# Merged bias of the first feed-forward layer computed before the weight merging, gates taken straight from PSUM, filling products left out

**Trace summary.** One profiled execution on the slowest core, in us unless ns is written; L12 is line 12 of the kernel. 1 busy time (PEld: TensorE's weight loads), 2 busy tenths in 40 slices (PEclk: granted clock), 3 DMA queues, 4 the chain that ended last, 5 costly groups with the idle time before them and its releaser, 6 DMA issues.

```text
span 211.6 us, 7823 instructions
## 1 busy us (share of the span) xinstructions
PE 176.7 (84%) x3432; PEld 121.3 (57%) x3432; DVE 134.4 (64%) x247; ACT 120.6 (57%) x223; POOL 55.5 (26%) x80
## 2 busy tenths in 40 slices
PE   0797999999999999898899999999999999980000
PEld 0233444466668765544788888888877777760000
DVE  2594146466999899784596666666664444489750
ACT  2131365387794523588475777777763333356991
POOL 2001681584278546000000000000070000037740
PEclk9999999999999999999999999999999999997555
DMA  6999994222200000000013121213000000000112
GB/s 203 384 392 386 375 300 110 83 84 64 59 6 3 5 3 3 6 0 0 3 31 86 55 64 46 71 37 81 5 5 3 3 3 3 3 3 0 39 47 69
DMA packets 9265, 16.51 MB, mean 78 GB/s; under 512 B 1598, under 2 KB 4350, under 8 KB 8720
## 3 DMA queue, kind: packets, MB, share of 16 engines
q1 hardware_dynamic: 9232, 16.02, 23.8%
HBM read 15.20 MB, written 0.82 MB: 76 GB/s over the span
## 4 chain that ended last, share of the span: by engine, by line
PE 62%; DVE 14%; ACT 11%; SPq 4%; DMA 4%; issue 3%; ACTq 0%
PE PS L1387 16%; DVE arena L382 8%; PE PS L1078 8%; PE PS L1409 7%; PE PS L1128 5%; ACT t L769 5%; PE PS L1246 4%; PE PS L1399 4%; PE PS L1172 4%; DMA arena<-windows 4%; PE PS L1187 3%; SPq L403 2%; PE PS L1146 2%; SPq L398 2%; PE PS L1098 2%
## 5 line engine op out<-in xcount | busy, mean ns | idle before, releaser
L382 DVE COPY arena<-PS 128x1024 f32<-128x1024 f32 x32 | 39.0, 1224 | 32.4 <-PE PS L1387 32.4
L381 ACT ACTIVATE arena<-PS 128x1024 f32<-128x1024 f32 x32 | 32.7, 1024 | 21.0 <-PE PS L1387 20.9
L1387 PE MATMUL PS<-gates,wrow 32*128 32x128 f32 x1024 | 37.2, 282 | 1.7 <-DVE arena L382 0.7
L1387 PEld LDWEIGHTS PS<-gates,wrow 32*128 32x128 f32 x1024 | 31.4, 186 | 7.8 <-DVE arena L382 5.3
L1078 PE MATMUL PS<-arena,hid 128*128 128x512 f32 (+1 forms) x64 | 27.3, 564 | 7.7 <-ACT hid L560 6.2
L1078 PEld LDWEIGHTS PS<-arena,hid 128*128 128x128 f32 x64 | 11.4, 205 | 21.7 <-issue 15.7
L539 POOL TENSOR_TENSOR t<-t,lnaff 128x2048 f32<-128x2048 f32 x1 | 4.6, 4568 | 71.2 <-PE PS L1399 71.2
L1433 PE MATMUL PS<-arena,hid 128*32 128x128 f32 x512 | 17.3, 276 | 0.0
L1409 PE MATMUL PS<-arena,t 128*32 128x128 f32 x512 | 17.3, 276 | 0.0
L769 ACT ACTIVATE t<-t,nms,rsl 128x128 f32<-128x128 f32 x32 | 13.4, 480 | 2.4 <-DVE nms L1048 2.4
L734 ACT ACTIVATE hid<-hid 128x400 f32<-128x400 f32 x16 | 8.5, 537 | 10.7 <-DVE hid L1005 10.7
(11 more groups left out here) (133 smaller groups left out, 302.5 us busy)
## 6 DMA issues: line engine op xcount, KB each, us to landing
arena<-windows SPq DMA_DIRECT2D x24, 256.0 KB, 8.2
wrow<-ffn_weights SPq DMA_DIRECT2D x32, 128.0 KB
hid<-conv_filter SPq DMA_DIRECT2D x8, 320.0 KB, 6.3
wrow<-ffn_weights SPq DMA_DIRECT2D x64, 8.0 KB
cst<-consts SPq DMA_DIRECT2D x1, 840.0 KB, 11.6
out<-t SPq DMA_DIRECT2D x16, 50.0 KB
cst<-consts SPq DMA_DIRECT2D x1, 322.0 KB, 9.3
arena<-windows SPq DMA_DIRECT2D x4, 64.0 KB, 8.7
```

What stands on the lines that cost most here:

```text
L381: return eng.activation(dst, PS[:, b:b + 2, :], ACT.Copy)
L382: return eng.tensor_copy(dst, PS[:, b:b + 2, :])
L1387: mm = pe.matmul(PS[:, merge_bank(n) + r, :].rearrange("p (b k j) -> p k b j", k=4, j=NJ)[:, k], wrow[32 * r:32 * r + 32, w], gates[32 * r ...
```

**Starting point.**

| | us |
|---|---|
| median of three runs (lowest to highest) | 214.38 (212.93 to 216.39) |
| the profiled execution, its own time | 213.37 |
| its span, from the first to the last instruction | 211.6 |
| TensorE busy (matmuls) in the span | 176.7 (84%) |
| VectorE, ScalarE, GpSimd busy | 134.4, 120.6, 55.5 |
| mean granted TensorE clock, as a share of 2.4 GHz | 0.956 |

**Reference program.**

```python
gh = relu(einsum('bsd,hd->bsh', x, gfc1_w) + gfc1_b)
g = (einsum('bsh,eh->bse', gh, gfc2_w) + gfc2_b).mean(axis=1)   # 8 gates per image
W1m = W1 + einsum('be,efd->bfd', g, tv_W1)                      # one 512 x 128 matrix per image
b1m = b1 + g @ tv_b1                                            # one bias of 512 per image
W2m = W2 + einsum('be,edf->bdf', g, tv_W2)
b2m = b2 + g @ tv_b2
h = relu(einsum('bsd,bfd->bsf', x, W1m) + b1m[:, None, :])
out = einsum('bsf,bdf->bsd', h, W2m) + b2m[:, None, :]
```

**Modification.**

- The five filling products at L1370 are gone, and `keep_clock` with them.
- `gates` no longer comes from `gate1`: both of its halves read the gate sums in PS bank 1, with a factor and a summand for each slice from a small new tile `rowg`, which VectorE makes earlier, between `x2_scale(1)` and `x2_scale(2)`. The wait between `gate1` and `gates` is gone.
- The four products of the merged bias stand ahead of the first merge. Chunk c has its weights in partitions 32 c to 32 c + 17 of a new tile `b1w`, takes its gates from the same partitions of `gate1`, and writes bank 4 + c: four row tiles, four banks. They wait for `gate1`, for the row loads and for the last take-out of banks 6 and 7 (`x2t_ready`, for which merge 1 waited before).
- VectorE's copy of `b1m` follows the gates, and merge 1, the first to write banks 4 to 7, waits for it.
- `b1w` is loaded by eight transfers of its own, in SyncE's queue right behind `tvb`, which loses its first 512 columns.

```diff
-        tvb = sb("tvb", F + D, KR)
+        tvb = sb("tvb", D, KR)
+        b1w = sb("b1w", P)
+        rowg = sb("rowg", 2 * NJ)
...
             for r in range(NR):
                 sp.dma_start(rowc[32 * r:32 * r + KR, :], cst_d[G0:G0 + KR, a:b]).then_inc(rows_loaded, 16)
-            a, b = COL["tvb1"][0], COL["tvb2"][1]
+            a, b = COL["tvb2"]
             sp.dma_start(tvb[0:RE, :], cst_d[0:RE, a:b]).then_inc(rows_loaded, 16)
             sp.dma_start(tvb[RE:KR, :], cst_d[RB:RB + NJ, a:b]).then_inc(rows_loaded, 16)
+            for c in range(NC):
+                a = COL["tvb1"][0] + c * P
+                sp.dma_start(b1w[32 * c:32 * c + RE, :], cst_d[0:RE, a:a + P]).then_inc(rows_loaded, 16)
+                sp.dma_start(b1w[32 * c + RE:32 * c + KR, :], cst_d[RB:RB + NJ, a:a + P]).then_inc(rows_loaded, 16)
...
             x2_scale(1)
+            dve.wait_ge(rows_loaded, 16 * (NR + 2 + 2 * NC))
+            dve.tensor_scalar(rowg[:, 0:NJ], rowc[:, 1:1 + NJ], 1.0 / NS, None, ALU.mult).then_inc(rowg_ready, 1)
+            dve.tensor_scalar(rowg[:, NJ:], rowc[:, 1:1 + NJ], rowc[:, 0:1], None, ALU.mult).then_inc(rowg_ready, 1)
             x2_scale(2)
             x2_scale(3)
             gate_sum(1)
             gate_sum(2)
             gate_sum(3)
+            dve.wait_ge(rowg_ready, 2)
             dve.wait_ge(gfc2_done, 1)
-            dve.wait_ge(rows_loaded, 16 * (NR + 2))
             dve.tensor_scalar(gate1, PS[:, 1, 0:NI], 1.0 / NS, rowc[:, 0:1], ALU.mult, ALU.add).then_inc(gate1_done, 1)
-            dve.wait_ge(gate1_done, 1)
             for j in range(NJ):
-                dve.tensor_scalar(gates[:, :].rearrange("p (b j) -> p j b", j=NJ)[:, j], gate1, rowc[:, 1 + j:2 + j], None,
-                                  ALU.mult).then_inc(gates_ready, 1)
+                dve.tensor_scalar(gates[:, :].rearrange("p (b j) -> p j b", j=NJ)[:, j], PS[:, 1, 0:NI], rowg[:, j:j + 1],
+                                  rowg[:, NJ + j:NJ + j + 1], ALU.mult, ALU.add).then_inc(gates_ready, 1)
+            dve.wait_ge(b1_done, 1)
+            dve.tensor_copy(b1m, PS[:, 4:8, 0:NI]).then_inc(b1_ready, 1)
...
                     i = NQ * (cc - 1) + q
-                    if i == 0:
-                        dve.wait_ge(b1_done, 1)
-                        dve.tensor_copy(b1m, PS[:, 6, 0:NC * NI].rearrange("p (c b) -> p c b", c=NC)).then_inc(b1_ready, 1)
                     if i == 1:
                         dve.wait_ge(b1_ready, 1)
...
             mm.then_inc(gfc2_done, 1)
-            keep_clock(5, 2)
+            pe.wait_ge(gate1_done, 1)
+            pe.wait_ge(rows_loaded, 16 * (NR + 2 + 2 * NC))
+            pe.wait_ge(x2t_ready, NQ)
+            for c in range(NC):
+                f = slice(32 * c, 32 * c + KR)
+                mm = pe.matmul(PS[:, 4 + c, 0:NI], b1w[f, :], gate1[f, :], start=True, stop=True)
+            mm.then_inc(b1_done, 1)
             pe.wait_ge(gates_ready, NJ)
...
                 if n == 1:
-                    pe.wait_ge(x2t_ready, NQ)
+                    pe.wait_ge(b1_ready, 1)
...
                 if i >= 2:
                     pe.wait_ge(biased, i - 1)
-                elif i == 0:
-                    pe.wait_ge(b1_ready, 1)
...
-                    if (cc, q) == (1, 0):
-
-                        for c in range(NC):
-                            mm = pe.matmul(PS[:, 6, c * NI:(c + 1) * NI], tvb[:, c * P:(c + 1) * P], gate1[0:KR], start=True, stop=True)
-                        mm.then_inc(b1_done, 1)
```

More of the change, by code:

```diff
@@ L319, in build @@
         gates_ready = sem("gates_ready")
+        rowg_ready = sem("rowg_ready")
         b1_done = sem("b1_done")
@@ L1238, in x2_turn @@
                 mm.then_inc(x2_turned, 1)
-            def keep_clock(n, bank):
-                for _ in range(n):
-                    pe.matmul(PS[:, bank, 0:P], ident, ident, start=True, stop=True)
             def keep_long(n, bank):
@@ L1429, in apply2 @@
                 pe.matmul(PS[:, 4 + q, c * D:(c + 1) * D], gtok[:, im:im + 4, :].rearrange("p b q -> p (b q)"),
-                          tvb[:, F:F + D].rearrange("p (j s) -> p s j", j=NJ), start=(c == 0), stop=False, skip_group_check=True)
+                          tvb[:, :].rearrange("p (j s) -> p s j", j=NJ), start=(c == 0), stop=False, skip_group_check=True)
                 for b in range(QI):
```

**Effect.** The kernel now needs 0.5% less time.

The changed kernel takes 212.12 us, the median of 20 runs (211.11 to 213.46), against 213.24 for the kernel before (20 runs, 212.46 to 216.39). The ratio is 0.995 with a 95% interval of 0.9934 to 0.9966, so the change is worth 1.1 us (0.7 to 1.4), half a per cent. The profiled execution after took 212.49 with a span of 210.7.

A forecast was written before the change was run, and what follows sets the result against it. The first layer's merging was taken as bound by TensorE, its start alternating with VectorE's take-outs. Gains of 0.5 at the first merge and 0.6 at merge 5 make 1.1: 213.9 - 1.1 = 212.8 us, range 211.3 to 215.3.

The forecast's parts named there:

- Fillers and first merge: Start of the merging: without the fillers' tail the first merge starts at about 103.07 instead of 103.57, gaining 0.5 us.
- Gates: VectorE ahead of the first merge: PSUM makes each gate 0.03 us dearer, the dropped wait pays; ready at 103.03.
- gates later from PSUM: Rival at the gates: strictly in sequence, ready at 103.25; gain 0.27 there, 0.87 in all, 213.0 us; chance 0.18.
- Bias products: TensorE ahead of the first merge: eight passes on four row tiles take 0.28 plus some 0.1 us, through at 103.03.
- The rival that they run one after another: Bias products ahead of the first merge: row tiles don't help, passes take 1.01; gain 0.45, 213.45 us; chance 0.12.
- Copy, merge 1 and loads: VectorE's copy ends near 103.55, before merge 1's turn at 104.2; loads up to 2.4 us later are covered; no cost.
- Merge 5: After the fifth merge: of 1.01 us taken off TensorE, 0.32 idle and 0.1 standstill come back; 0.6 remain.
- Sum: Whole kernel: 0.5 + 0.6 = 1.1 us; everything from merge 5 to the last store moves up by that.
- The signs: Profile checks: gate products' end to first merge 0.8 us, bias products 0.3 to 0.45, merge 5's wait 0.3, clock 1.00.
- The clock rival: Behind the gates, without fillers: clock falls to 1.2 GHz for five merges; 4.8 us slower, 218.7 us; chance 0.03.

The follow-up runs named there:

- gates_sbuf: Changed kernel with the two gates made from gate1 in SBUF again, without rowg and its wait; ratios to the kernel before 0.9922 and, run again, 0.9968.
- after_again: The changed kernel once more, no edit; ratio to the kernel before 0.9932.
- before_again: The kernel before once more, no edit, for its clock; first merge 1.67 us and merge 5 9.89 us after the last gate sum's end.
- one_row_tile: Changed kernel with all four bias products on one row tile, same place ahead of the first merge; ratio to the kernel before 0.9999.
- before_third: The kernel before, profiled a third time, no edit; first merge 1.68 us and merge 5 9.89 us after the last gate sum's end.
- one_row_tile_2: Second run of the changed kernel with all four bias products on one row tile; ratio to the kernel before 1.0013.

**Why the prediction was right, step by step.**

*Fillers and first merge.* The forecast was 0.5; the change shows 0.34 there, and fillers out alone 0.45. The mechanism stands: the fillers' tail was all that held the first merge. The term was too large in the change because of the gates.

*Gates.* This is the term that was mis-sized. The forecast had them ready 0.70 after `gate1`'s start; they took 0.79, and `gate1` came 0.07 later for the extra wait on `rowg`, a cost that the sum did not have. Together that is the 0.16 by which the gain at the first merge fell short. I had priced the PSUM source at 0.03 from `gate1` itself; the gates' own form is dearer by 0.334 - 0.253 = 0.08, though two scalars instead of one may have a share in that. The Trainium skill's fixed parts (page "VectorE: DVE Perf Modes", section on the TRN2 errata) differ by 62 cycles, which at the 0.96 GHz of the same table is, as an estimate, 0.065 us; the prediction rounded that up to 0.1. With its 0.08 the trace is nearer to that than to my 0.03. The rival "gates later from PSUM" put them 0.92 after `gate1`'s start and the gain at the first merge at 0.27; the truth lies between it and the forecast, at the first merge nearer to the rival. gates_sbuf shows that the direct gates, with their wait, lose 0.11.

*Bias products.* Forecast 0.28 plus about 0.1, measured 0.45 from a standstill and 0.38 in a stream; on one row tile 1.10. The rival that they run one after another is refuted. The weight loads show the difference: on one row tile the starts of the eight are spread over some 0.8 us, on four over 0.1. What the page "TensorE: Matmul & The Clock Gate" of the Trainium skill says in its part on packing small matmuls, that a weight load overlaps running products only on another row group, fits both.

*Copy, merge 1 and loads.* Costless, as forecast: the copy ended 0.8 ahead of the first merge's end. The first `wrow` load was issued at 27.13 instead of 25.76 us, and no load stands in the chain behind the gates.

*Merge 5.* Forecast: an idle of 0.32, and 1.3 from the fifth merge's end to merge 5. Measured 0.33, and 111.17 - 109.87 = 1.30. So of the 1.01 taken off TensorE some 0.6 remained.

*Sum.* Forecast 1.19 at merge 5's start and 1.1 from there on; the trace gives 0.95 and 0.88. The missing 0.23 or so are the gates' 0.16 and the first merge's standstill of 0.07, which I had counted for merge 5 and not for the first. The measured 1.1 (0.7 to 1.4) covers both sums; that it equals the forecast to a tenth is luck, for the traces show 0.88. In absolute terms the forecast was 0.7 too high, 212.8 against 212.12: its base, 213.9 out of four times, is 213.24 in the median of twenty.

*The signs.* From the gate products' end to the first merge I had named 0.8, and it is 0.94 (1.31 before); the 0.45 of the bias products lies at the edge of 0.3 to 0.45; merge 5's wait of 0.33, the 1.30 from the fifth merge's end to merge 5 and the 2.71 per quarter from merge 6 on came as named. A lower clock ahead of the last product was to show me wrong. It appears in after_again, but in before_again too, so that sign does not tell the change from the kernel before.

*The clock rival.* I gave it a price of 4.8 us on the slow side and put its place right behind the gates. There the clock did fall in one profile out of thirteen, one of the nine without fillers (one_row_tile, neither of the two of the change itself), and cost 0.91 on the way to merge 5, not 5.9: it came back after 3 us, and part of the time the merges wait for the take-outs anyway. Nothing shows that the fillers prevented this; one in nine against none in four is no evidence. The mean clock of the timed runs doesn't show it either: 4 of 31 runs of the change lie at 0.950 or lower, 4 of 12 with the fillers put back into it.

**What to carry to other kernels.**

Filling products only belong where their tail is out before the real work is released: here five of them held the first merge for 0.45 us, and no run showed a use of them. Before taking work off an engine that is the chain, look at what stands next in the row: of 1.01 us taken away 0.33 came back as a wait for a take-out that had 0.7 us to spare. Small products with few rows fitted into a wait here because each took a row tile and a bank of its own. Reading PSUM directly was no gain over a copy in SBUF that is made anyhow: it cost 0.11 us, with the extra wait that it brought.

**What the runs showed that I had not expected.**

In five of thirteen profiles, of the kernel before and of changed ones alike, the granted clock fell to 0.50 (1.2 GHz) for a while between 88 and 96 us, at the end of the attention. Ahead of it TensorE had been busy for 3.42 us of 84 to 88 in before_again, hardly less than the 3.58 in before_third and more than the 3.22 in the first profile of the kernel before, and in these two the clock stayed at 1.00. From the first product of L1222 (L1228 to L1231 in the changed kernels) to the last gate sum's end it then took 18.56 to 19.96 us, against 17.2 to 17.7 in the eight profiles without it. That is more than most parts of this change are worth, and one source of the spread in the times of both kernels: of the 27 runs of the kernel before that one_row_tile_2's ratio rests on, the four with a mean granted clock of 0.950 or lower have a median of 213.95, the others 213.05. Why it falls in some executions and not in others, no run here shows.
